# Products of the identity with the residual, into an unread bank, at the head of seven small stages and in four pauses

### Which function is being tuned?

```python
def _layernorm(x, axis=-1, eps=1e-05):
    m = jnp.mean(x, axis=axis, keepdims=True)
    v = jnp.var(x, axis=axis, keepdims=True)
    return (x - m) / jnp.sqrt(v + eps)
...
    x = x + _L0_xattn_ref(ctx_1024, _layernorm(x, axis=-1), ...)     # heavy: 1601 context rows per batch
    x = x + _L0_attn_ref(_layernorm(x, axis=-1), ...)                # mLSTM
    x = x + _L0_ffn_ref(_layernorm(x, axis=-1), ...)                 # 8 experts, top 2
    x = x + _L1_xattn_ref(_layernorm(x, axis=-1), ctx_1024, ...)     # heavy
    x = x + _L1_attn_ref(_layernorm(x, axis=-1), ...)                # sums of causal exponentials
    x = x + _L1_ffn_ref(_layernorm(x, axis=-1), ...)                 # 8 experts, top 2
    x = x + _L2_xattn_ref(_layernorm(x, axis=-1), ctx_1024, ctx_1024, ...)   # heavy
    x = x + _L2_attn_ref(_layernorm(x, axis=-1), ...)
    x = x + _L2_ffn_ref(_layernorm(x, axis=-1), ...)                 # 8 experts, top 2
    x = x + _L3_xattn_ref(ctx_1024, _layernorm(x, axis=-1), ...)     # heavy
    x = x + _L3_attn_ref(_layernorm(x, axis=-1), ...)                # latent attention
    x = x + _L3_ffn_ref(_layernorm(x, axis=-1), ...)                 # gated recurrence
```

```python
def _L1_attn_ref(hidden_states, Wq, Wk, fc1_w, fc1_b, fc2_w, fc2_b):
    ...
    q = _apply_rope(q, pos, ROPE_BASE)
    k = _apply_rope(k, pos, ROPE_BASE)
    scores = jnp.einsum('bqhd,bkhd->bhqk', q.astype(jnp.float32), k.astype(jnp.float32)) / HDIM ** 0.5
    exp_qk = jnp.where(causal[None, None], jnp.exp(scores), 0.0)
    o = jnp.swapaxes(exp_qk.sum(axis=-1), 1, 2)
    o = jax.nn.relu(o @ fc1_w.T + fc1_b)
    return o @ fc2_w.T + fc2_b

def _L3_ffn_ref(x, wf, uf, bf, wi, ui, bi, wc, uc, bc, wo, uo, bo, in_c):
    ...
    def step(c, xt):
        ft = jax.nn.sigmoid(xt @ wf.T + c @ uf.T + bf)
        it = jax.nn.sigmoid(xt @ wi.T + c @ ui.T + bi)
        gt = jnp.tanh(xt @ wc.T + c @ uc.T + bc)
        c = ft * c + it * gt
        return (c, None)
    c_final, _ = lax.scan(step, c0, x)
    return jnp.tanh(jnp.einsum('tbi,oi->tbo', x, wo) + c_final @ uo.T + bo)
```

### What does the change do?

A helper `keep_clock_pe` issues products of the 128x128 identity with two tiles of the residual (256 columns, f32) into a PSUM bank that nothing reads before it is next written. It waits for no semaphore and signals none. It is called with 7 products at the head of TensorE's program in `moe_stage` (three stages), `mlstm_stage` (L0 attention), `causal_exp_stage` (L1 attention), `latent_attention_stage` (L3 attention) and `gated_recurrence_stage` (L3 ffn); with 14 ahead of the transposes of `h_tok` in L0 attention; with 7 in each of two waits of L1 attention; and with 2 behind the transposes in the recurrence. Nothing else changes.

```diff
@@ moe_stage
         @block.tensor
         def _(pe):
 
+            keep_clock_pe(nc, core, hid[0], 7)
             for t in range(TILES):
                 if t % 4 == 0:
                     pe.wait_ge(y_ready, t // 4 + 1)
...
+def keep_clock_pe(nc, core, bank, times):
+
+
+    for _ in range(times):
+        nc.tensor.matmul(bank[:, 0:2 * P], core.ident[:], core.lat[:, 0:2, :], start=True, stop=True)
...
@@ mlstm_stage
+            keep_clock_pe(nc, core, bank[7], 7)
             turn_tiles_pe(nc, pe, core.ident[:], y[:], bank[0:2], y_ready, 1, y_turned, by_halves=True)
...
             sums(PAIRS - 2)
             sums(PAIRS - 1)
 
+            keep_clock_pe(nc, core, bank[5], 14)
             turn_tiles_pe(nc, pe, core.ident[:], h_tok[:], bank[2:4], h_gated, 1, h_turned)
             pe.wait_ge(hT_kept, 2)
...
@@ causal_exp_stage
         @block.tensor
         def _(pe):
+            keep_clock_pe(nc, core, bank[5], 7)
             pe.wait_ge(loaded, 16 * LOADS)
...
                 if t % 2:
                     mm.then_inc(qk_done, 1)
+            keep_clock_pe(nc, core, bank[0], 7)
             pe.wait_ge(qk_turned_by_pos, 1)
...
             mm.then_inc(scores_done, 1)
+            keep_clock_pe(nc, core, bank[4], 7)
             pe.wait_ge(hidden_ready, 1)
...
@@ latent_attention_stage
+            keep_clock_pe(nc, core, bank[3], 7)
             turn_tiles_pe(nc, pe, core.ident[:], y[:], bank[0:2], y_ready, 1, y_turned, by_halves=True)
             pe.wait_ge(yT_kept, 2)
...
@@ gated_recurrence_stage
         @block.tensor
         def _(pe):
+            keep_clock_pe(nc, core, bank[7], 7)
             turn_tiles_pe(nc, pe, core.ident[:], y[:], bank[0:2], y_ready, 1, y_turned, by_halves=True)
+            keep_clock_pe(nc, core, bank[7], 2)
             pe.wait_ge(yT_kept, 2)
```

### Where does the old version spend its time?

One profiled execution on the slowest core, in us unless ns is written; L12 is line 12 of the kernel. 1 busy time (PEld: TensorE's weight loads), 2 busy tenths in 40 slices (PEclk: granted clock), 3 DMA queues, 4 the chain that ended last, 5 costly groups with the idle time before them and its releaser, 6 DMA issues. The chain is left out here.

```text
span 2841.0 us, 43966 instructions
## 1 busy us (share of the span) xinstructions
PE 2559.5 (90%) x16307; PEld 2149.4 (76%) x16307; DVE 1786.9 (63%) x3733; ACT 1631.6 (57%) x2865; POOL 1403.1 (49%) x1111
## 2 busy tenths in 40 slices
PE   5999999587999999999976898796999999999777
PEld 4899998376999999999965766594677777777547
DVE  7888874545555555555534544617888888888472
ACT  4888885335766666666633343433666666666333
POOL 1877875111766666666620052204766756666140
PEclk9999999789999999999986998798999999999885
DMA  3323231022011111111004041202000000000000
GB/s 111 97 81 107 80 86 37 14 57 62 24 42 29 36 36 36 36 36 36 13 6 133 1 117 30 60 1 79 25 13 24 13 24 25 13 25 2 3 1 8
DMA packets 222574, 117.83 MB, mean 41 GB/s; under 512 B 21368, under 2 KB 217632, under 8 KB 222368
## 3 DMA queue, kind: packets, MB, share of 16 engines
q1 hardware_dynamic: 222368, 115.11, 14.7%
HBM read 100.39 MB, written 13.64 MB: 40 GB/s over the span
## 5 line engine op out<-in xcount | busy, mean ns | idle before, releaser
L851 POOL TENSOR_TENSOR L_xattn_held<-L_xattn_held,L_xattn_shift 128x512 f32<-128x512 f32 (+1 forms) x613 | 763.0, 1291 | 286.0 <-ACT L_xattn_shift L772 285.9
L569 PEld LDWEIGHTS L_xattn_acc<-L_xattn_rows,L_xattn_held 128*128 128x128 f32 (+2 forms) x5120 | 618.4, 192 | 34.8 <-DVE L_xattn_mixed L954 9.2
L569 PE MATMUL L_xattn_acc<-L_xattn_rows,L_xattn_held 128*128 128x129 f32 (+2 forms) x5120 | 627.9, 275 | 5.5 <-DVE L_xattn_mixed L954 5.5
L975 DVE TENSOR_TENSOR L_xattn_running<-L_xattn_ring,L_xattn_running 128x512 f32<-128x512 f32 (+1 forms) x384 | 264.2, 688 | 270.0 <-PE L_xattn_ring L551 258.4
L762 ACT ACTIVATE L_xattn_held<-L_xattn_held 128x512 f32<-128x512 f32 (+2 forms) x640 | 400.4, 631 | 0.2
L1617 POOL TENSOR_TENSOR L_xattn_projected<-L_xattn_along,L_xattn_crossed 128x512 f32<-128x512 f32 (+1 forms) x256 | 271.5, 1072 | 256.0 <-DVE L_xattn_crossed L1684 254.0
L755 ACT COPY L_xattn_held<-L_xattn_ring 128x512 f32<-128x512 f32 (+1 forms) x416 | 243.3, 585 | 227.8 <-DVE L_xattn_running L975 193.2
L549 PE MATMUL L_xattn_ring<-L_xattn_queries_hi,L_xattn_keys_hi 128*128 128x512 f32 (+2 forms) x640 | 281.3, 440 | 3.4 <-DVE L_xattn_keys_lo L879 2.0
L551 PE MATMUL L_xattn_ring<-L_xattn_queries_hi,L_xattn_keys_lo 128*128 128x512 f32 (+2 forms) x640 | 253.7, 396 | 0.0
L550 PE MATMUL L_xattn_ring<-L_xattn_queries_lo,L_xattn_keys_hi 128*128 128x512 f32 (+2 forms) x640 | 253.1, 395 | 0.0
L1324 PE MATMUL L_xattn_sums<-L_xattn_probT,L_xattn_rows 128*128 128x256 f32 (+2 forms) x896 | 242.5, 382 | 0.6 <-ACT L_xattn_mixed L1506 0.6
(11 more groups left out here) (588 smaller groups left out, 4818.9 us busy)
## 6 DMA issues: line engine op xcount, KB each, us to landing
L_xattn_raw<-in_ctx SPq DMA_DIRECT2D x16, 768.0 KB
context_normalised<-L_xattn_fresh SPq DMA_DIRECT2D x16, 768.0 KB
L_xattn_rows<-context_normalised SPq DMA_DIRECT2D x16, 768.0 KB
first_loads_fresh<-in_ctx SPq DMA_DIRECT2D x16, 768.0 KB
L_xattn_rows<-in_ctx SPq DMA_DIRECT2D x16, 768.0 KB
opening_staged<-in_ctx SPq DMA_DIRECT2D x16, 768.0 KB
L_xattn_xhat<-context_normalised SPq DMA_DIRECT2D x16, 768.0 KB
L_ffn_w<-in_L_ffn_W SPq DMA_DIRECT2D x2, 896.0 KB, 5.4
```

The source lines that it names most:

```text
L569: mm = nc.tensor.matmul(acc[:, c // 2, c % 2 * WIDE:(c % 2 + 1) * WIDE], held[0:n, u % 2, k, c * P:(c + 1) * P], rows[0:n, b % 2, k, :], s ...
L851: nc.gpsimd.tensor_tensor(tile, tile, shift[0:keys_of_tile[k]], ALU.subtract).then_inc(shifted, 1)
L975: seen = nc.vector.tensor_tensor(most, bank, most, ALU.max)
```

### How long did it take before?

| | us |
|---|---|
| time, median of 3 runs | 2846.2 (2842.02 to 2846.78) |
| span of the profiled execution, which is the only time that its trace gives | 2841.0 |
| TensorE (PE) busy in it | 2559.5 (90%) |
| VectorE (DVE) busy | 1786.9 (63%) |
| ScalarE (ACT) busy | 1631.6 (57%) |
| GpSimd (POOL) busy | 1403.1 (49%) |

### What was expected?

TensorE at half clock was taken to bound the heads of the touched stages; 2 + 6 + 6 + 2 + 1 - 3 = 14 us faster gave 2832 us, 8 in 10 between 2819 and 2842.

### What happened to the run time?

The edit saved 0.62% of the run time.

The changed kernel takes 2827.65 us (median of 4 runs, 2825.72 to 2831.43), the kernel before in the same comparison 2846.49 us. The ratio is 0.9938, 95% interval 0.9925 to 0.9952: 18.8 us faster. The profiled execution has a span of 2823.9 us and a time of 2825.85 us.

What follows compares the result with a forecast made beforehand.

Steps and rivals of the forecast that it cites:

- What bounds the stages: Heads of the touched stages: TensorE counts, at half clock (0.50 to 0.56), idling ahead of each stretch while VectorE normalises or rotates.
- The burst's overrun, 3 us of cost over seven heads: Stage heads: seven cold products take 5.7 us, overrun VectorE by up to 0.6 us, delay transposes; about 3 us cost.
- The price of one product: Added 256-column products: 0.41 us each at full clock, 0.82 at half; seven take 2.9 us warm, 5.7 us cold.
- L0 attention, 2 us: L0 attention's stretch of 6.87 us at clock 0.50: 2 us gained from the raised clock.
- Three expert stages, 6 us: Heads of the three expert stages: 2 us gained in each from the raised clock.
- L1 attention, 6 us: L1 attention's two stretches: 6 us gained of the 8 that halving them would give.
- the way to slower: Clock falls in pauses behind bursts; L1 attention's run cold, 5.7 us against 4.44, every head overruns: about 2853 us, chance 0.06.
- L3 attention 2 us, recurrence 1 us: L3 attention and L3's recurrence: gains of 2 us and 1 us from the raised clock.
- The 14 products: nothing: L0 attention's pause: the 14 added products end some 7 us before the pause does, so they gain nothing.
- The recurrence does not hold the clock: Recurrence: its 64-column products kept PE busy 43.91 of 46.16 us and the clock stayed 0.50; credited only 1 us.

### Why was the prediction right, and which terms were off?

The forecast was 14 us faster, 2832 us with a range of 2819 to 2842; measured were 18.8 us faster, 2827.65 us. The main cause is TensorE's granted clock. (A burst is the group of products added at one place.) From 5 to 12 us into each of the seven touched stages it was 0.50 before (1.2 GHz) and 0.74 to 1.00 on average after (2.4 GHz being 1.00), and the products there got up to twice as fast: in L1 attention the eight records of the f32 transposes of `y` took 1.04 us instead of 1.91, and the projection 3.69 us instead of 6.17. With products of 64 columns in the same places, which kept TensorE busy without a gap (6.21 us per burst at six of the seven heads) but left the clock at 0.50 behind all seven, the kernel took 2855.19 us against 2844.82, so it is the clock and not the occupation that pays. With 3 products instead of 7 at the heads and in two pauses of L1 attention, the clock stayed at 0.50 in five of the seven stages and the kernel took 2842.53 us against 2844.82.

The Trainium skill, "TensorE: Matmul & The Clock Gate", Part 1, says that the throttled clock is the default state and that activity releases it; the 0.50 from 5 to 12 us into all seven stages before, and its rise behind the bursts of 256 columns, agree. Behind the 64-column bursts, with TensorE busy throughout, it stayed at 0.50 all the same.

- **What bounds the stages.** Forecast: TensorE at half clock at the heads, idle ahead of them for VectorE. The clock is right, by the above. In L1 attention the wait was another: VectorE had `y` ready 5.08 us into the stage, but TensorE began 6.37 us in, when the weights had landed.
- **The burst's overrun, 3 us of cost over seven heads.** This step was wrong, and by the two traces it is the larger part of the miss. The seven products of a head were taken to run cold, at half clock, for 5.7 us, past VectorE's 5.1 us. In the trace they took 3.26 to 6.29 us, because in six of seven stages the clock rose inside the burst or was still up. Measured from the start of the stage, the transposes of `y` ended later only in L0 attention (by 0.05 us) and in the recurrence, whose burst was cold throughout (6.29 us, 0.9 us later); elsewhere they ended 0.4 to 1.1 us earlier. Summed over seven heads, that is 1.9 us gained and not 3 us lost.
- **The price of one product.** It was read from a 512-column line of 3.27 us (eight records) that was taken to be at full clock. It was not: its granted clock was 0.58, and the same line took 1.94 us once the clock was 1.00. The price came out near the truth all the same (2.9 and 5.7 us for seven; measured 3.26 and 6.29), and that was luck: a 256-column record of the burst took about as long as a 512-column record of that line (3.26 / 14 = 0.23 us against 1.94 / 8 = 0.24 at full clock), so the error in the columns made up for the error in the clock.
- **L0 attention, 2 us:** 2.84 us by the two traces. The clock fell again behind its later pause of some 3 us, as before (0.58 over the products from 531.69 to 533.66 us). Right in kind.
- **Three expert stages, 6 us:** 1.10, 3.17 and 2.27, together 6.54 us. The sum came out near the 6, by some luck, as the even split was not right: in the L0 experts the clock fell back to 0.50 while the 8-column products of the gate ran, and of the wide products behind them eleven still ran at half clock, about 0.63 us each, where eight had done so before the change; what that stage gained lies ahead of them.
- **L1 attention, 6 us:** 6.54 us in the one trace of the whole change, but not as a rule. Its three bursts alone gave 2843.21 us against 2844.82, ratio 0.9995 (0.9986 to 1.0005), and 36.94 us for the stage instead of 31.53. There the burst found the clock still up and was over in 3.26 us; TensorE idled 3.89 us behind it, and the clock fell ahead of the projection. With 14 products at that head the burst lasted until 0.79 us before the weights landed, the clock stayed at 1.00 through the projection, and the stage took 32.18 us. It is one trace of each, so chance in the clock is not ruled out. The cold burst that overruns its pause, which the prediction gave as the way to slower, showed in the first of these two traces: 5.83 us in a pause of 3.8.
- **L3 attention 2 us, recurrence 1 us:** 0.82 and 1.30 us. In the traces with only the heads they were 1.8 to 1.9 and 2.9 to 3.1 us shorter than before, so the single trace of the whole change is no measure of either term; in it the recurrence paid 0.9 us of overrun. The trace before is no firm measure either: L3 attention, left as it was, took 92.21 and 91.26 us in the traces of the two kernels that change L1 attention alone, and 89.94 us before. Neither term is known to better than some 2 us.
- **The 14 products: nothing.** Right. They ended 6.75 us before their pause did, and the transposes behind took 1.97 us as before; the stage took 67.22 and 68.21 us in the traces of the two kernels with the heads but without them, and 67.67 with them.
- **The recurrence does not hold the clock.** Right. Its steps began at full clock, and the clock fell some 5 us later; from 2774.82 to 2810.61 us the clock was 0.50 while TensorE was busy for 34.83 of 35.79 us.

Six heads without L1 attention gave 2832.14 us against 2844.32 (ratio 0.9955, 0.9939 to 0.9972), all seven without the pauses 2828.93 against 2844.82 (0.9947, 0.9931 to 0.9964), the whole 0.9938 (0.9925 to 0.9952). The order is that of the forecast, but these intervals overlap: what the pauses' bursts add is not settled by the times. In the trace of the seven heads alone, the products behind L1 attention's pauses of 4.44 and 3.79 us were back at half clock, so they do add something there. That the one trace of the whole change has 61.81 us for L2 attention, which was not touched, where the traces of seven other kernels have 65.35 to 65.83, shows how little one execution says of a few us.

### What carries over to other kernels?

Where TensorE waits at the head of a small stage and then runs at a granted clock of 0.50, wide products into an unread bank can buy the clock back: with 256 columns they did here, with 64 they did not. Look for stretches where TensorE sets the pace at 0.50 behind a wait. Size the burst to end when the wait ends, and ask what it does at either clock: seven products took 6.29 us at half clock and 3.26 us where the clock was already up, and where 3.89 us of idle time followed the short burst, the clock fell ahead of the projection. Judge single stages over several traces, since the clock rose and fell at other moments in each of them.

### What was not expected of the hardware?

- Products of 64 columns, busy without a gap for 6.21 us, did not raise the clock in any of the six stages where the burst ran so, nor in L1 attention with its burst of 5.53 us, while behind the 7 products of 256 columns the granted clock from 5 to 12 us into the stage was 0.74 to 1.00 in all seven.
- The clock outlasted some pauses and not others: at L1 attention's head it was still up behind an idle time of 2.65 us, and in the two traces with bursts in that stage alone it stayed up through the burst, while with the whole change it fell 0.85 us into the same burst; behind that stage's pauses of 4.44 and 3.79 us, where no burst filled them, it was gone. The same 7 products at the head of the L2 expert stage took 4.95, 5.55 and 5.62 us in the traces of the whole change, of the seven heads alone and of six heads. The Trainium skill, "TensorE: Matmul & The Clock Gate", Part 1, calls the number of slow products at the start run-variable; these three times agree, and so do the 3.26 to 6.29 us of the seven heads in one trace.
